# A decoder layer on one core: every engine walks the same steps in another order, and four more unread transposes are made at the start

## The chip, the cores and the metric

The kernel runs on one core of one Trainium2 chip. Its time is the device time of one execution in microseconds (us), and the median of several executions is what is compared. The engines are called as the profile calls them: PE is TensorE (matrix products and transposes), PEld its loading of weights, DVE is VectorE, ACT is ScalarE, POOL is GpSimd, SP is SyncE, which here only starts transfers. Each engine works through its own list of instructions in order and waits on semaphores that the others raise.

## The reference

The input is 2048 tokens (16 sequences of 128) of 256 features, and a context of the same size. Three blocks follow each other, each on the layer-normed stream and added back to it:

```
x = x + attention(layernorm(x))         # 16 heads, latent of 72, causal, keys and values shared by the heads
x = x + sigmoid(layernorm(x)) * wkv     # wkv: forward and backward decaying scans over the context
x = x + experts(layernorm(x))           # 8 experts of width 512, the best two of each token, gated silu
```

In the attention, `q = x @ Wd_w`, scores are `q @ Wdkv` over the shared latent `Wdkv`, the softmax runs over 128 keys under a causal mask, and `y = attn @ Wdkv` goes through `out_w`. In the experts, each token's two experts are chosen by its router scores, and only the chosen products are needed. All arrays are fp32.

## The kernel before, in words

The 16 sequences make four groups of four. For each group the first norm's output is transposed (steps `tx.1`), keys (`kt`) and values (`va`, `vb`) are made, and queries (`q.k.i`) for two sequences at a time in five parts. The attention is cut into 64 units, each one sequence and four heads. Unit n passes through seven steps on four engines: `S.n` (scores on TensorE, row maxima on VectorE, four exps on ScalarE), `N.n` (reciprocals on VectorE, the multiplication with them on GpSimd), `T.n` (four transposes on TensorE, the copy on ScalarE) and `Y.n` (the product with the values on TensorE, the copy to `ZT` on VectorE, a repacking transfer on SyncE). There are two banks for scores, one for transposed probabilities and one for the mixed values, so that `T.n+1` waits for the copy of `T.n`, and `Y.n+1` for the copy of `Y.n`. When a sequence's four units are packed, `O.b.0` to `O.b.3` project it (line 903; the last sequence is projected head by head, line 888).

Beside this run the scans over the context for each group and half (`w1` to `w8`, `wa`; `w1.0.0` is the first and needs a decay table that GpSimd fills after the weights of the queries are split), ending in `wb` (four transposes on TensorE, a copy on ScalarE). Then, group by group, come the gate (`sig`), the second sum (`x2`), the third norm (`xn.3`, `tx.3`), the router scores (`lg`), the choice (`r1`, `r2`, `ra`), the ranks of the tokens within their experts (`r3`: eleven small products on TensorE, lines 926 and 930, read by VectorE), the gate values (`rw`) and the scatter of token numbers into the experts' lists (`r4`: indirect transfers that GpSimd starts, line 1769).

Once three groups are scattered, VectorE plans the first five tiles of 256 tokens (`p1.0` to `p3.0`), GpSimd loads their token lists (`gtk`) and the first tile's weights (`gw`) and gathers rows (`lxg`), TensorE transposes them (`tg`), and the experts' products begin: `up.j.n` (24 products, each operand split into a high and a low part, three products for one), `si`, `hd`, `sh` for the hidden values, `dn.j`, and `ao.j`, the adding of a tile's rows to the output. `sw.j.k` makes the high and low parts of a tile's weights on ScalarE and VectorE. There are 16 such tiles and seven of 128 tokens, whose products are not split. The adds of all tiles go one behind the other, each waiting for the one before to have landed.

What sets the order: each engine's program loops over a string of step names (`SYNC_STEPS`, `TENSOR_STEPS`, `VECTOR_STEPS`, `SCALAR_STEPS`, `GPSIMD_STEPS`). An engine does nothing ahead of its list, so a step that waits holds back all that stands behind it. A further list, `STEPS`, gives the counts that the semaphores wait for.

The places that matter below: `transpose_xn` calls `idle_products`, transposes of the identity whose result nobody reads; `copy_queries` (line 1103), which waits for TensorE's query products, and whose count lets TensorE overwrite the bank two parts later; `ctx_exp` (line 1123), which waits for the decay table; `load_first_w`, which waits until all `wb` transposes are done.

```
ac.wait_ge(s_d0, 1)                            # ctx_exp, w1
pe.wait_ge(s_qp, q_tiles(k, i - 2))            # queries, k == 0 and i > 1
po.wait_ge(s_wb, total["wb"])                  # load_first_w, gw
```

Of the kernel before, what the change touches and what calls it, by code (L numbers as in the profile page):

```python
# [89 lines left out]
def gathered(j):  # L90
# [100 lines left out]
    ctx.0 q.0.0 q.0.1 q.0.2 q.0.3 q.0.4 q.1.0 q.1.1 ctx.1 q.1.2 q.1.3 q.1.4 Y.1 Y.3 q.2.0 q.2.1 Y.5 Y.7 q.2.2 q.2.3 q.2.4 ctx.2 Y.9 Y.11 Y.13 Y.15  # L191
    q.3.0 q.3.1 Y.17 q.3.2 q.3.3 q.3.4 q.4.0 q.4.1 Y.19 ctx.3 Y.21 Y.23 q.4.2 q.4.3 q.4.4 Y.25 xd.0.0.4 Y.27 Y.29 Y.31 q.5.0 q.5.1 q.5.2 Y.33 q.5.3
    out.0.0.4 q.5.4 q.6.0 Y.35 q.6.1 Y.37 Y.39 q.6.2 q.6.3 q.6.4 q.7.0 Y.40 Y.41 Y.42 Y.43 Y.44 Y.45 Y.46 Y.47 xd.1.0.4 q.7.1 Y.48 q.7.2 q.7.3 q.7.4
    Y.49 Y.50 owh out.1.0.4 Y.51 Y.52 Y.53 Y.54 Y.55 Y.56 Y.57 Y.58 Y.59 ltk.3 ltk.4 xd.2.0.4 lw.1.1 lw.2.1 lw.1.2 xd.3.0.2 lw.2.0 lw.1.0 xd.3.2.2
    lw.2.2 lw.3.0 out.2.0.4 out.3.0.2 out.3.2.2 lw.3.1 lw.3.2 lw.4.1 lw.4.0 lw.5.0 lw.6.0 ltk.5 ltk.6 lw.5.1 lw.6.1 lw.4.2 lw.5.2 ltk.7 ltk.8 ltk.9
    lw.7.0 lw.6.2 lw.7.1 lw.8.0 lw.8.1 ltk.10 ltk.11 ltk.12 ltk.13 lw.7.2 lw.9.0 lw.9.1 ltk.14 lw.10.1 lw.8.2 lw.10.0 lw.11.1 lw.9.2 lw.10.2 lw.11.0
    ltk.15 lw.12.1 ltk.16 lw.12.0 lw.13.0 lw.11.2 lw.12.2 ltk.17 ltk.18 lw.13.1 lw.14.1 lw.13.2 lw.14.0 ltk.19 ltk.20 ltk.21 lw.15.0 lw.15.1 lw.17.0
    lw.16.0 lw.14.2 lw.15.2 lw.17.1 ltk.22 lw.18.0 lw.16.2 lw.16.1 lw.17.2 lw.18.1 lw.19.1 lw.18.2 lw.19.2 lw.19.0 lw.20.2 lw.20.1 lw.21.1 lw.20.0
# [7 lines left out]
    T.14 Y.13 T.15 Y.14 S.18 T.16 Y.15 S.19 Y.16 S.20 tx.1.2.0.4.0 q.3.2 T.17 S.21 q.3.3 Y.17 O.2.0 tx.1.2.0.4.1 q.3.4 O.2.1 T.18 S.22 O.2.2 wb.1.1
    S.23 kt.2 O.2.3 T.19 Y.18 O.3.0 T.20 q.4.0 O.3.1 O.3.2 T.21 Y.19 S.24 q.4.1 O.3.3 S.25 S.26 T.22 Y.20 q.4.2 T.23 Y.21 q.4.3 S.27 Y.22 T.24 q.4.4
    Y.23 q.5.0 S.28 Y.24 T.25 S.29 Y.25 O.4.0 T.26 S.30 va.2 O.4.1 O.4.2 O.4.3 O.5.0 T.27 Y.26 S.31 Y.27 T.28 S.32 q.5.1 T.29 Y.28 T.30 O.5.1 Y.29
    tx.3.0.0.4.0 S.33 O.5.2 O.5.3 T.31 Y.30 tx.3.0.0.4.1 S.34 S.35 q.5.2 Y.31 T.32 lg.0.0.4.0 lg.0.0.4.2 q.5.3 S.36 S.37 wb.2.0 r3.0.0.4 Y.32 T.33
# [17 lines left out]
    w8.0.1.3 S.8 Y.3 N.7 S.9 Y.4 w3.1.0 S.10 bn.1.3.0.2 agg.1.3.0.4 Y.5 N.8 N.9 Y.6 w4.1.0 w5.1.0 N.10 Y.7 nmb.1.2.0.4 S.11 S.12 Y.8 w8.1.0.0 w8.1.0.1
    w8.1.0.2 w1.1.1 w2.1.1 w8.1.0.3 w3.1.1 N.11 N.12 S.13 w4.1.1 w5.1.1 Y.9 Y.10 S.14 N.13 S.15 N.14 N.15 w8.1.1.0 S.16 Y.11 w8.1.1.1 N.16 Y.12 S.17
    w8.1.1.2 Y.13 vb.1 N.17 Y.14 S.18 Y.15 w8.1.1.3 S.19 Y.16 add.0 N.18 S.20 N.19 tx.1.2.0.4.0 w1.2.0 w2.2.0 w3.2.0 Y.17 S.21 w4.2.0 N.20 w5.2.0 N.21
    tx.1.2.0.4.1 w8.2.0.0 S.22 w1.2.1 w2.2.1 w3.2.1 w8.2.0.1 S.23 w8.2.0.2 w8.2.0.3 bn.2.0.0.0 Y.18 Y.19 S.24 w8.2.1.0 add.1 N.22 N.23 bn.2.0.0.2  # L230
# [1682 lines left out]
```

## Time and profile before

| | us |
|---|---|
| median of three runs | 571.36 |
| the three runs | 566.57, 572.0, 571.36 |
| the profiled execution | 570.25 |
| its span, first to last instruction | 568.6 |
| TensorE busy in the span | 522.9 (92%) |
| VectorE, ScalarE, GpSimd busy | 362.2, 330.3, 317.5 |
| mean granted TensorE clock | 0.966 of full speed |

A page of the profile gives busy times and shares by engine and the costliest groups of instructions. The windows cut the span into stretches and give for each how long the engines were busy, the granted clock (1.00 is full speed, 0.50 is half) and the share of the transfer engines. The timeline lists instructions by start, with the idle time of the engine before them and what ended it. The chain of waits follows the execution back from its last instruction; where it says "another core or an unknown queue", the engine waited for something whose release no record shows.

### The profile page before, as it was taken

Reading aid. Unit: us, or ns where it says so; the run is one execution under the profiler, and the core shown is the slowest. Engines: PE = TensorE matmul, PEld = TensorE weight load, DVE = VectorE, ACT = ScalarE, POOL = GpSimd, SP = SyncE. Lnnn points to the kernel's source line nnn. Section 1 sums busy time; section 2 is a strip of 40 time slices with the busy share of each in tenths; the row PEclk is TensorE's granted clock in tenths of the full one; section 3 lists DMA queues with packets and bytes.
Section 4 is the critical chain, followed back from the end, with each engine's and each line's share of the span. In section 5 each row is a group of like instructions: output and inputs, shape, how many; then the busy total and the mean of one; then the engine's idle time right before and its main releaser. Section 6 shows DMA issues by size and latency. Waiting matters only on the chain.

```text
span 568.6 us, 10632 instructions
## 1 busy us (share of the span) xinstructions
PE 522.9 (92%) x3546; PEld 456.1 (80%) x3546; DVE 362.2 (64%) x745; ACT 330.3 (58%) x947; POOL 317.5 (56%) x277
## 2 busy tenths in 40 slices
PE   7789999999999999999986898998999999999992
PEld 7776887788778877878764666887999999999991
DVE  3788885897757686654766536787768776743010
ACT  4667757667677557565664035656666864853220
POOL 3757559464452445664486652653687647754333
PEclk9999999999999999999999869797999999999997
DMA  7630330222321232121461146854789888989910
GB/s 213 226 116 25 103 106 31 84 77 72 113 78 43 67 104 85 45 60 34 132 163 26 30 132 215 277 137 94 208 258 223 260 212 224 279 277 270 294 12 2
DMA packets 53222, 76.84 MB, mean 135 GB/s; under 512 B 10174, under 2 KB 41663, under 8 KB 52839
## 3 DMA queue, kind: packets, MB, share of 16 engines
q1 hardware_dynamic: 43322, 65.09, 36.1%
q0 software_dynamic: 9040, 10.93, 10.0%
q8 instruction: 28, 0.46, 0.3%
q10 hardware_dynamic: 804, 0.15, 0.1%
q14 instruction: 28, 0.22, 0.1%
HBM read 49.28 MB, written 9.49 MB: 103 GB/s over the span
## 4 chain that ended last, share of the span: by engine, by line
PE 55%; DVE 15%; issue 7%; ACT 6%; DMA 6%; POOL 4%; another core or an unknown queue 4%; POOLq 1%; SPq 0%; ACTq 0%; DVEq 0%
PE P L782 17%; PE P L875 8%; PE PO L782 7%; PE PO L903 6%; PE P L858 6%; DMA out<-Y,TK 4%; PE P L866 3%; ACT EB L1110 2%; DVE arena L1365 2%; PE P L854 2%; DVE cxa L1370 2%; PE P L919 2%; DVE small L1324 2%; DVE arena L1363 2%
## 5 line engine op out<-in xcount | busy, mean ns | idle before, releaser
L1726 POOL TENSOR_TENSOR EB<-EB,small 128x512 f32<-128x512 f32 x64 | 72.0, 1138 | 95.0 <-DVE small L1328 94.9
L1110 ACT ACTIVATE EB<-P,small 128x128 f32<-128x128 f32 x256 | 90.6, 376 | 29.9 <-DVE small L1324 19.8
L782 PE MATMUL P<-GT,WF 128*128 128x256 f32 x768 | 99.5, 291 | 4.5 <-DVE GT L1259 2.2
L782 PEld LDWEIGHTS P<-GT,WF 128*128 128x128 f32 x768 | 96.9, 199 | 5.2 <-DVE GT L1259 3.8
L1819 POOL DMA_INDIRECT out<-Y,TK x39 | 67.9, 1741 | 56.5 <-ACT Y L1204 26.5
L1115 ACT ACTIVATE PT<-P 128x512 f32<-128x512 f32 x64 | 38.6, 603 | 63.5 <-PE P L866 49.7
L875 PE MATMUL P<-PT,V 128*72 128x512 f32 x128 | 67.9, 613 | 6.5 <-DVE ZT L1339 6.5
L858 PEld LDWEIGHTS P<-KT,qT 72*128 72x128 f32 x512 | 68.1, 194 | 6.6 <-issue 2.9
L1339 DVE COPY ZT<-P 72x512 f32<-72x512 f32 x64 | 43.2, 676 | 44.2 <-PE P L875 44.2
L858 PE MATMUL P<-KT,qT 72*128 72x128 f32 x512 | 68.5, 277 | 0.6 <-DMA qT<-qP 0.6
L903 PE MATMUL PO<-Ow,zP 128*128 128x256 f32 x270 | 66.7, 390 | 0.0
L903 PEld LDWEIGHTS PO<-Ow,zP 128*128 128x128 f32 x270 | 51.2, 197 | 12.0 <-issue 6.0
L1783 POOL DMA_INDIRECT cxa<-xd,TK x39 | 47.0, 1206 | 20.6 <-issue 10.2
L1110 ACT ACTIVATION_READ_ACCUMULATOR EB<-P,small 128x1 f32 x256 | 55.1, 215 | 0.0
L782 PE MATMUL PO<-WF,HR 128*128 128x256 f32 x384 | 51.7, 293 | 3.0 <-DVE HR L1259 1.9
L782 PEld LDWEIGHTS PO<-WF,HR 128*128 128x128 f32 x384 | 49.3, 200 | 3.6 <-issue 3.6
L1324 DVE TENSOR_REDUCE small<-P 128x4 f32<-128x512 f32 x64 | 42.3, 672 | 14.2 <-PE P L858 13.1
L866 PEld LDWEIGHTS P<-ident,EB 128*128 128x128 f32 x256 | 30.8, 144 | 19.2 <-issue 11.2
L866 PE MATMUL P<-ident,EB 128*128 128x128 f32 x256 | 39.9, 279 | 3.7 <-ACT PT L1115 3.6
L1103 ACT ACTIVATE qP<-P,small 128x256 f32<-128x256 f32 x72 | 31.1, 486 | 18.4 <-PE P L782 13.1
L1769 POOL DMA_INDIRECT xs<-TKS,SL x32 | 32.0, 999 | 17.2 <-issue 9.0
L854 PE MATMUL P<-maskr,identr 128*128 128x512 f32 x64 | 34.8, 544 | 5.0 <-ACT EB L1110 4.5
(242 smaller groups left out, 949.0 us busy)
## 6 DMA issues: line engine op xcount, KB each, us to landing
WR<-wf SPq DMA_DIRECT2D x27, 512.0 KB, 5.2
arena<-wf SPq DMA_DIRECT2D x24, 512.0 KB
qT<-qP SPq DMA_DIRECT2D x72, 128.0 KB
WS<-wf SPq DMA_DIRECT2D x12, 512.0 KB, 5.8
zP<-ZT SPq DMA_DIRECT2D x80, 72.0 KB
zP<-ZT SPq DMA_DIRECT2D x80, 36.0 KB
X<-x SPq DMA_DIRECT2D x4, 512.0 KB, 5.9
cxa<-ctxin SPq DMA_DIRECT2D x4, 512.0 KB, 4.9
```

What stands on the lines that cost most here:

```text
L782: r = e.matmul(o, lt(a), rt_(b), start=start and n == 0, stop=stop and n == 2, skip_group_check=skip)
L854: e.matmul(S[:, :], identr[:, :], maskr[:, :, :].rearrange("p a b -> p (a b)"), start=True, stop=False, skip_group_check=True)
L858: p = e.matmul(S[:, 128 * j:128 * j + 128], qT[k % 2][:, 4 * hq + j, c:c + 128], KT[g % 2][:, r:r + 128], start=False, stop=True, skip_gro ...
L866: p = e.transpose(PTB[:, 128 * j:128 * j + 128], EB[n % 3][:, j, :], ident[:, :])
L875: e.matmul(YB[0:L, :], V[g % 2][:, b % GB, :], PT[n % 2][:, :], start=True, stop=True).then_inc(s_Y, 1)
L903: p = e.matmul(o, zP[b // NB % 2][:, m, 128 * (b % NB):128 * (b % NB) + 128], Ow[:, m, :], start=m == 0, stop=m == NQ - 1)
L1110: e.activation(EB[i][:, j, :], S[:, 128 * j:128 * j + 128], ACT.Exp, bias=NM[i][:, j:j + 1], accum_out=SM[i][:, j:j + 1]).then_inc(s_exp, 1)
L1324: e.tensor_reduce(NM[n % 3], SB[n % 2][:, :].rearrange("p (h s) -> p h s", h=4), AX.X, ALU.max, negate=True).then_inc(s_max, 1)
L1339: e.tensor_copy(ZT[buf][:, :, c:c + 128], YB[0:L, :].rearrange("p (h t) -> p h t", h=4)).then_inc(s_z, 1)
L1726: e.tensor_tensor(EB[i][:, :, :], EB[i][:, :, :], SM[i].unsqueeze(2).broadcast_to([128, 4, 128]), ALU.mult).then_inc(s_prob, 1)
L1783: e.indirect_dma_start(XG[i][:, a_, :], None, xd[0:(TN * 3 // 4, TN + 1)[phase(j)], :], bass.IndirectOffsetOnAxis(ap=TK[:, j, a_, 0:1].bit ...
L1819: e.indirect_dma_start(outr, bass.IndirectOffsetOnAxis(ap=TK[:, j, a_, 0:1].bitcast(i32), axis=0), Y[j % 2][:, a_, :], None, bounds_check= ...
```

## The change

The five strings of step names are permuted; each holds the same steps as before, every one once. `STEPS` is untouched. The call `idle_products(80)` ahead of the first norm's first transpose becomes `idle_products(84)`. Of the tables a few rows:

```diff
 TENSOR_STEPS = """
-    tx.1.0.0.4.0 tx.1.0.0.4.1 q.0.0 q.0.1 q.0.2 q.0.3 q.0.4 kt.0 q.1.0 va.0 S.0 q.1.1 S.1 q.1.2 S.2 S.3 tx.1.1.0.4.0 T.0 S.4 S.5 T.1 Y.0 tx.1.1.0.4.1
...
+    tx.1.0.0.4.0 tx.1.0.0.4.1 q.0.0 q.0.1 q.0.2 q.0.3 kt.0 q.0.4 q.1.0 va.0 S.0 S.1 q.1.1 tx.1.1.0.4.0 q.1.2 S.2 S.3 T.0 tx.1.1.0.4.1 q.1.3 S.4 S.5
...
             def transpose_xn(kind, g, b0, nb, k):
                 if (kind, g, k) == (1, 0, 0):
-                    idle_products(80)
+                    idle_products(84)
                 pe.wait_ge(s_xn, 2 * nth("xn", kind, g, b0, nb - 2))
```

Three places show what moves. The first is ScalarE's list right behind the first two evictions of the transposed norm (`xnTa`). `qP` are the evicted queries from the two banks P0 and P4, L1123 is `w1.0.0`, the rows with L1130 and L1136 are `w2` and `w4`. Before:

```order
L1085 ACTIVATE xnTa<-P3 128x512
L1103 ACTIVATE qP<-P0,small 128x256 x2
L1103 ACTIVATE qP<-P4,small 128x256 x2
L1123 ACTIVATE arena<-cxa 128x4x128
L1130 ACTIVATE cxa<-arena,small 128x512
L1136 ACTIVATE cxa<-arena,small 128x512
L1103 ACTIVATE qP<-P0,small 128x256 x2
```

Now:

```order
L1085 ACTIVATE xnTa<-P3 128x512
L1123 ACTIVATE arena<-cxa 128x4x128
L1103 ACTIVATE qP<-P0,small 128x256 x2
L1103 ACTIVATE qP<-P4,small 128x256 x2
L1103 ACTIVATE qP<-P0,small 128x256 x2
L1130 ACTIVATE cxa<-arena,small 128x512
L1103 ACTIVATE qP<-P4,small 128x256 x2
```

The first exp over the context now stands ahead of all query copies, where it stood behind the first two.

The second place is TensorE's list from the ranks of the third group (`r3.2`, L926 and L930) to the end of the attention. L854 and L858 are `S`, L866 `T`, L875 `Y`, L903 and L888 `O`, L910 `wb`. Before:

```order
L926 MATMUL P<-Mr,Utr 128x32
L930 MATMUL P<-Mr,onem 128x8 x10
L875 MATMUL P<-PT,V 72x512
L903 MATMUL PO<-Ow,zP 128x256 x3
L875 MATMUL P<-PT,V 72x512
L866 MATMUL P<-ident,EB 128x128 x4
L903 MATMUL PO<-Ow,zP 128x256 x4
L875 MATMUL P<-PT,V 72x512
L903 MATMUL PO<-Ow,zP 128x256 x11
L866 MATMUL P<-ident,EB 128x128 x4
L854 MATMUL P<-maskr,identr 128x512
L858 MATMUL P<-KT,qT 128x128 x4
```

Now:

```order
L930 MATMUL P<-Mr,onem 128x8 x10
L854 MATMUL P<-maskr,identr 128x512
L858 MATMUL P<-KT,qT 128x128 x4
L875 MATMUL P<-PT,V 72x512
L866 MATMUL P<-ident,EB 128x128 x4
L875 MATMUL P<-PT,V 72x512
L854 MATMUL P<-maskr,identr 128x512
L858 MATMUL P<-KT,qT 128x128 x4
L854 MATMUL P<-maskr,identr 128x512
L858 MATMUL P<-KT,qT 128x128 x4
L875 MATMUL P<-PT,V 72x512
L903 MATMUL PO<-Ow,zP 128x256 x7
```

The ranks come earlier, and the scores of the last two units (`S.62`, `S.63`) now stand ahead of the projections of sequences 12 and 13, where they stood behind them; the transposes `wb.3.1`, which stood before the ranks, now follow the projection of sequence 13.

The third place is GpSimd's list behind the last scatters of the third group. L1769 are the scatters, L1801 with the rows before it is a load of a tile's token list, L1793 one of weights, L1726 is `N`. Before:

```order
L1769 DMA xs<-TKS,SL 18432x2 x8
L1721 TENSOR_TENSOR small<-small 128x2
L1726 TENSOR_TENSOR EB<-EB,small 128x512
L1800 TENSOR_LOAD PI
L1800 ISA x2
L1801 ISA
L1801 DMA TK<-xs 128x4
```

Now:

```order
L1769 DMA xs<-TKS,SL 18432x2 x6
L1726 TENSOR_TENSOR EB<-EB,small 128x512 x2
L1769 DMA xs<-TKS,SL 18432x2 x4
L1800 TENSOR_LOAD PI
L1800 ISA x2
L1801 ISA
L1801 DMA TK<-xs 128x4
```

The first token lists are now loaded right behind the scatters, ahead of the multiplication `N.62` and of a norm's power (L1721), which stood between.

## Rows read from the trace of the kernel before

**Rows 1.** Windows by stage: stretch, length, busy by engine, granted clock, transfer share, GB/s.
```profile
0.00:57.00 57.00, 47.32 (x341) 41.39 (x342) 39.19 (x78) 37.34 (x116) 34.61 (x48) 1.00 0.46 145
57.00:284.00 227.00, 223.71 (x1407) 181.46 (x1406) 161.86 (x329) 149.14 (x551) 121.00 (x101) 1.00 0.25 77
284.00:352.00 68.00, 55.28 (x265) 40.85 (x266) 37.55 (x126) 28.18 (x96) 42.13 (x46) 0.90 0.36 101
352.00:397.00 45.00, 39.74 (x264) 38.40 (x265) 35.16 (x107) 26.43 (x39) 20.40 (x17) 0.81 0.64 188
397.00:525.40 128.40, 125.66 (x1051) 124.83 (x1049) 84.62 (x104) 80.97 (x130) 84.31 (x56) 1.00 0.88 244
```
**Rows 2.** Timeline of TensorE, start: start, us, instruction, [idle before <- its end].
```profile
1.77 10.32 PE L797 MATMUL P<-ident 128*128 128x128 f32 x80 [1.77 <-POOL ident L1684]
13.65 1.10 PE L808 MATMUL P<-ident,XN 128*128 128x128 f32 x8 [1.57 <-ACT XN L1077]
...
30.59 1.16 PE L858 MATMUL P<-KT,qT 72*128 72x128 f32 x8 [0.56 <-DMA qT<-qP]
```
**Rows 3.** Timeline of ScalarE, start: first query copy and first context exp.
```profile
18.19 0.84 ACT L1103 ACTIVATE qP<-P,small 128x256 f32<-128x256 f32 x2 [2.75 <-PE P L782]
...
20.88 0.63 ACT L1123 ACTIVATE arena<-cxa 128x512 f32<-128x512 f32 x1 [0.41 <-POOL D L1715]
```
**Rows 4.** Timeline of TensorE, from the third group's ranks to the first tile.
```profile
303.68 0.26 PE L926 MATMUL P<-Mr,Utr 128*128 128x32 f32 x1
...
304.91 1.06 PE L875 MATMUL P<-PT,V 128*72 128x512 f32 x2
...
310.97 1.13 PE L875 MATMUL P<-PT,V 128*72 128x512 f32 x2 [3.71 <-DVE ZT L1339]
...
325.84 1.08 PE L866 MATMUL P<-ident,EB 128*128 128x128 f32 x4 [2.80 <-ACT PT L1115]
...
331.63 1.95 PE L875 MATMUL P<-PT,V 128*72 128x512 f32 x2 [0.87 <-DVE ZT L1339]
...
351.87 0.39 PE L782 MATMUL P<-GT,WF 128*128 128x256 f32 x1 [2.17 <-DVE GT L1259]
```
**Rows 5.** Chain of waits: start, us, what; pieces of TensorE work at full clock.
```profile
56.62 1.39 PE P L782 x12
58.01 0.23 PE P L854
58.24 0.89 PE P L858 x8
...
340.78 0.44 PE P L866 x4
341.22 0.87 PE PO L903 x4
342.09 1.73 PE PO L888 x8
343.81 0.86 PE P L875 x2
```
**Rows 6.** Chain of waits: the pieces whose releaser no record shows.
```profile
305.66 3.51 another core or an unknown queue
...
313.02 12.06 another core or an unknown queue
...
377.45 6.56 another core or an unknown queue
```
**Rows 7.** Windows around two drops of the granted clock.
```profile
310.00:316.00 6.00, 5.03 (x15) 3.70 (x16) 5.29 (x25) 0.60 (x1) 5.00 (x5) 0.72 0.15 39
324.00:336.00 12.00, 9.29 (x24) 5.99 (x25) 5.62 (x17) 5.07 (x20) 4.84 (x7) 0.57 0.20 52
```
**Rows 8.** Timeline: first tile's weights, GpSimd's load and ScalarE's first two copies.
```profile
334.15 0.55 POOL L1793 DMA_DIRECT2D arena<-wf  x1 [0.67 <-issue]
...
341.75 1.99 ACT L1175 ACTIVATE WF<-arena 128x1024 fp32r<-128x1024 f32 x2
```

More of the change, by code:

```diff
@@ L190 @@
 SYNC_STEPS = """
[L191 to L198, printed above, removed]
@@ new lines @@
+    out.1.0.4 lw.3.2 lw.3.1 lw.4.1 lw.3.0 lw.4.0 out.2.0.4 out.3.0.2 out.3.2.2 lw.5.0 lw.5.1 ltk.5 ltk.6 ltk.7 lw.6.0 lw.6.1 lw.4.2 ltk.8 lw.5.2
+    lw.7.0 lw.8.0 ltk.9 ltk.10 lw.6.2 lw.7.2 ltk.11 lw.7.1 ltk.12 ltk.13 ltk.14 ltk.15 lw.8.1 lw.9.0 lw.10.0 ltk.16 lw.9.1 lw.8.2 ltk.17 lw.10.1
+    lw.11.0 ltk.18 ltk.19 ltk.20 ltk.21 lw.11.1 lw.9.2 lw.10.2 lw.12.0 lw.12.1 lw.13.1 lw.13.0 lw.14.0 ltk.22 lw.11.2 lw.14.1 lw.12.2 lw.15.0 lw.13.2
+    lw.17.0 lw.15.1 lw.14.2 lw.15.2 lw.16.0 lw.18.0 lw.16.2 lw.17.1 lw.17.2 lw.16.1 lw.19.0 lw.20.0 lw.18.1 lw.18.2 lw.19.1 lw.20.1 lw.19.2 lw.21.0
@@ L206 @@
[L206 to L209, printed above, removed]
@@ L227 @@
[L227 to L230, printed above, removed]
@@ new lines @@
+    tx.1.3.0.4.0 w8.3.0.0 w8.3.0.1 N.36 N.37 Y.34 S.38 S.39 tx.1.3.0.4.1 bn.2.1.0.0 w1.3.1 w2.3.1 w3.3.1 w4.3.1 w5.3.1 S.40 Y.35 N.38 S.41 N.39
+    w8.3.0.2 N.40 Y.36 add.3 w8.3.0.3 Y.37 S.42 N.41 Y.38 bn.2.1.0.2 agg.2.1.0.4 N.42 nr.1.0.4 Y.39 S.43 N.43 S.44 x2.1.0.0.0 S.45 w8.3.1.0 Y.40
+    rw.0.0.4 w8.3.1.1 w8.3.1.2 w8.3.1.3 Y.41 Y.42 N.44 N.45 x2.1.0.2.0 S.46 S.47 bn.3.1.0.0 N.46 N.47 S.48 bn.3.1.0.2 agg.3.1.0.4 nmb.3.1.0.4 Y.43
+    add.4 vb.3 Y.44 S.49 N.48 S.50 Y.45 N.49 Y.46 Y.47 Y.48 S.51 S.52 lgc.1.0.4 N.50 N.51 r1.1.0.4 S.53 r2.1.0.4 ra.1.0.4 Y.49 S.54 N.52 N.53 add.5
@@ new lines @@
+    bn.2.2.0.0 bn.2.2.0.2 agg.2.2.0.4 nr.2.0.4 S.55 Y.50 x2.2.0.0.0 Y.51 x2.2.0.2.0 bn.3.2.0.0 S.56 N.54 bn.3.2.0.2 agg.3.2.0.4 S.57 r3.1.0.4
+    nmb.3.2.0.4 N.55 Y.52 N.56 N.57 rw.1.0.4 S.58 S.59 Y.53 Y.54 N.58 lgc.2.0.4 r1.2.0.4 r2.2.0.4 ra.2.0.4 S.60 Y.55 N.59 r3.2.0.4 Y.56 S.61 rw.2.0.4
+    N.60 N.61 Y.57 p1.0 p2.0 Y.58 Y.59 S.62 S.63 p3.0 add.6 Y.60 bn.2.3.0.0 N.62 N.63 agg.2.3.0.2 Y.61 nr.3.0.2 x2.3.0.0.1 bn.3.3.0.0 agg.3.3.0.2
+    sw.0.0 Y.62 sw.0.1 Y.63 nmb.3.3.0.2 add.7 bn.2.3.2.0 agg.2.3.2.2 tg.0 nr.3.2.2 x2.3.2.2.1 bn.3.3.2.0 agg.3.3.2.2 nmb.3.3.2.2 sw.1.0 tg.1 sw.1.1
@@ L272 @@
+    sh.14.1 tg.16 sh.15.0 dn.13 sw.15.2 si.15.1 tg.17 sh.15.1 si.16.0 si.17.0 dn.14 tg.18 tg.19 dn.15 tg.20 si.18.0 si.19.0 dn.16 dn.17 tg.21 si.20.0
+    tg.22 dn.18 dn.19 dn.20 si.21.0 si.22.0 dn.21 dn.22
 """
 GPSIMD_STEPS = """
[L275 to L276 removed]
```

130 lines of the change are left out of this document (66 added, 64 removed).

## The prediction

> **What bounds the kernel now.** I read the windows by stage first [rows 1]. The reader should see in which stage TensorE has time to give back. From 57 to 284 us it is busy 223.7 of 227.0 us, and from 397 to 525 us 125.7 of 128.4, both at full clock: there it is the bound, and a new order can win at most the 3.3 and 2.7 us of idling. Three stretches are loose: the start (47.3 busy of 57.0, so 9.7 idle), the passage from the attention to the experts (284 to 352 us: 55.3 of 68.0, at a mean clock of 0.90) and the first tiles (352 to 397 us: 39.7 of 45.0, at 0.81). Since nothing is computed that was not computed before, the change can only pay or cost in these.
>
> Then the timeline of TensorE through the passage [rows 4]. Three stops are to be seen: 3.71 us until `Y.58` (VectorE's copy of `Y.57` is late), 2.80 us until `T.61` (ScalarE's copy of `T.60` is late), 2.17 us until the first tile (VectorE's part of `GT` is late). The chain of waits says what made the first two late: pieces whose releaser no record shows [rows 6]. At 305.66 VectorE waits 3.51 us for the ranks, though their products are recorded as begun at 303.68 and the next product at 304.91 [rows 4]; at 313.02 ScalarE waits 12.06 us. Last the clock [rows 7]: after the first stop it is 0.72 in 6 us, after the second 0.57 in 12 us.
>
> **The change part by part.** The sum is made against the profiled execution, 570.25 us, which is 1.1 us under the median of 571.36.
>
> *Four more transposes.* 80 took 10.32 us, 0.129 each, and ended at 12.09; the next product began at 13.65, waiting for ScalarE [rows 2]. Four more are 0.5 us inside 1.57 us of waiting: nothing. Without that cover they would cost the 0.5.
>
> *The start.* ScalarE's first context exp, which ran at 20.88 because the decay table came then, now stands ahead of the first query copy, which ran at 18.19 [rows 3]. That copy cannot begin before 20.88 + 0.63 = 21.51, 3.3 us later. TensorE's third part of queries waits for it, and behind it the keys and the first scores, which began at 30.59 on the landing of the last queries [rows 2]. Against that, VectorE now takes the first two row maxima ahead of the second half's four scans, and ScalarE takes some scan steps later. ScalarE is busy only 37.3 of 57.0 us in this stage [rows 1], so most of the delay can be caught up before TensorE is saturated. Bounds: 3.3 later if nothing is, 2 earlier if the maxima win more. I take +0.5, nearer to the catching up, as ScalarE's 19.7 idle us are six times the delay.
>
> *The attention, 57 to 284 us.* Steps of every kind move by a few us of work each. Its 3.3 us of idling are the most that can be won; I bound a loss by the same. I take 0.
>
> *The passage.* I price TensorE's steps at full clock by [rows 5]: `S` 0.23 + 0.89 = 1.12, `T` 0.44, `Y` 0.86, `O` 0.87 for four records and so 3.9 for a sequence of 18, and 1.73 for each quarter of the last one; the ranks 1.23 from their start to the next product [rows 4]. From the ranks at 303.68 to the first tile at 351.87 are 48.2 us. In them stand the ranks 1.2, seven `Y` 6.0, five `T` 2.2, two `S` 2.2, three sequences 11.7, four quarters 6.9 and three small transpositions 0.9: 31.1. So 17.1 us are lost there: to the stops, and to work at half clock.
>
> In the new order `S.61`, `Y.56`, `T.58` and `wb.3.1` (0.44, priced as `T`) move from ahead of the ranks to behind them: the ranks come 2.9 us earlier, at 300.8, and the stretch grows by 2.9, and by 0.44 for the second tile's transposes, to 34.4. What is lost in it I add up so:
> - the wait for the ranks. VectorE's list still has `Y.56` and `S.61` behind `r3.2`, and TensorE has about 2.4 us of work before it needs them, as it had 2.1 before. Nothing in the order explains the 3.5 us, so I let them recur, with the half clock behind them: 6 us at 0.72 are 1.7 lost. Together 5.2.
> - the second stop goes. `S.62` and `S.63` now stand ahead of the projections of sequences 12 and 13, so their exps and products run while TensorE has 7.8 us of projections. Before, `S.62` came behind these, and TensorE had nothing else to do when `T.60` was late.
> - what is late next is `Y.61`, which stands behind `wb.3.1`: VectorE first adds sequences 12 and 13 to the stream, then copies `Y.60`. 1.0, by the 0.87 us stop at 331.63 [rows 4].
> - then `Y.63`: on ScalarE the two copies of the first tile's weights, 1.99 us [rows 8], now stand between `T.62` and `T.63`. 2.0.
> - then the first tile: `tg.0` is now ahead of the norm's transposes, but `up.0.0` still waits for `GT` as it did for 2.17 us [rows 4]. 2.1.
>
> That is 10.3, so the first tile starts at 300.8 + 34.4 + 10.3 = 345.5 instead of 351.87: **6.4 us earlier**. What each transfer adds: GpSimd's scatters are the same, its token lists now go ahead of `N.62`, which can be held until the scatters have landed, and so `T.62`; the weights' load waits for `wb.3.1`, and `N.63` stands behind it. SyncE's loads of the next weights wait for the last projection as before. Bounds: if the ranks' wait does not recur, 5.2 more is won, 11.6. If a second stop recurs with the half clock behind it (2.8, and 12 us at 0.57 are 5.2), 8.0 is lost again. The weights were copied 7.6 us after their load was started, with ScalarE not waiting [rows 8]; if they really take so long, the copies hold `T.63` some 2 us more. Together 6.4 - 8.0 - 2 = -3.6, a loss.
>
> Here the Trainium skill speaks against moving work about near idle stretches (TensorE: Matmul & The Clock Gate, section "What's actually happening"): the half rate is the array's default, and only activity lifts it. The trace agrees as far as it goes: both drops of [rows 7] follow a stop of 2.8 us or more. What this would do elsewhere is the third rival.
>
> *The first tiles, 352 to 397 us.* Here 5.3 us are idle and 19% of the clock is missing, 8.6 us. The products of tiles 0 and 1 and the second ranks change places only among themselves (`dn.0` now ahead of `up.2.0`). A wait without a recorded releaser stands here too, 6.56 us at 377.45 [rows 6]. I take 0, with 4 either way, by about half of the missing clock.
>
> *The rest.* The experts' 2.7 idle us and a tail whose last eight steps on TensorE are the old ones: 0, at most 1 either way.
>
> Sum: 570.25 + 0.5 - 6.4 = 564.35, rounded **564.4 us**, 1.2% under the median.
>
> **The rivals.**
> 1. *The stops were chance.* The ranks' wait does not recur. For it: it has no recorded cause, and the ranks of the second group show no such piece. Against it: there are three such pieces in 80 us. 564.4 - 5.2 = 559.2.
> 2. *The gain is given back, no change.* The first tile is not held by TensorE but by its inputs: weights that wait for a transpose now placed later, copies of them ahead of `T.63`, multiplications behind token loads. Then `up.0.0` starts near 351 again. For it: GpSimd's queue holds softmax and loads in one line. Against it: in the old order the weights were there before ScalarE came to them [rows 8]. 570.25 + 0.5 = 570.7, and with half of the gain left 567.5.
> 3. *Slower: the head of ScalarE's list.* Place: the first query copy behind the context exp. TensorE then stops for some 3 us after two parts of the queries, and by [rows 7] stops of that length have been followed by half clock. The work from the third part to the first scores I estimate from the 1.39 us of one part [rows 5]: three such parts 4.2, half a one for the values 0.7, the keys about as long as one part, 1.5, and 0.4 of small transposes: 6.8 us, which would take twice as long. Price 3.3 + 6.8 = 10.1 instead of 0.5; with the passage's gain, 564.35 + 9.6 = 574.0. It decides where the start loses more than 6.4 us. For it: the 57 to 284 us stage has no slack that would give it back [rows 1]. Against it: the old order idled 9.7 us in this stage and kept its clock at 1.00 [rows 1], and ScalarE, not TensorE, sets this stage's pace. By that rule of the Trainium skill the clock falls here; no row shows that it does.
>
> **How the numbers follow.** The forecast has 0.45, the chance stops 0.17, the gain given back 0.23, the slow start 0.15. The range leaves out a tenth at each side: at the low end it takes in the first rival with 2 us of the attention's idling, **557**; at the high end the third rival with 1 us more, **575**. About 1%, 5.7 us, is what a measurement of this kernel can tell from no change: the three runs lie 5.4 us apart. Against 571.36 that puts the limits at 565.7 and 577.1. The forecast's own range, 560.5 to 568.5, lies a little more than half under 565.7, which gives 0.27, and the first rival 0.17; with 0.02 of the second, faster is 0.46. Slower takes a part of the third and the end of the second, where stops are added in the attention: 0.12. The rest, 0.42, is no change.
>
> **What would show it.** The first query copy at about 21.5 us, and the start of the second queries' products for the attention (about 57 us before) within 1 us of the old one; the ranks of the third group at about 301 us and the first tile's first product at about 345; one stop of TensorE, not two, between these, and the clock at half for some 3 us there instead of 13. I would be wrong if the clock is at half in the first 57 us, if `T.62` or `T.63` waits more than 3 us for GpSimd or ScalarE, or if the first tiles lose what the passage won.

## The result: 1.0% slower

Over 42 executions each, the kernel before has a median of 569.84 us and the changed one 575.55 us; the ratio is 1.0099, with a 95% interval of 1.0077 to 1.0121. The forecast was 564.4 us, faster, with a range of 557 to 575. The profiled execution of the changed kernel took 573.34 us (span 571.7), 3.1 us more than that of the kernel before; most other executions of it are longer. Ratios leave disturbed executions out; the profiles of three experiments (`n8_early`, `hold_clock`, `start_mended`) are of such executions, and only single stops and what follows them are read from these, no totals.

The windows by stage, with the columns and stretches of [rows 1]:

```profile
0.00:57.00 57.00, 48.54 (x347) 43.83 (x348) 34.09 (x68) 35.24 (x112) 30.90 (x48) 0.97 0.46 145
57.00:284.00 227.00, 214.34 (x1327) 174.11 (x1326) 151.83 (x306) 140.88 (x522) 119.92 (x101) 0.98 0.22 68
284.00:352.00 68.00, 62.03 (x343) 47.43 (x341) 45.75 (x156) 36.08 (x127) 45.87 (x47) 1.00 0.42 121
352.00:397.00 45.00, 37.17 (x271) 36.06 (x272) 35.29 (x109) 28.02 (x41) 20.17 (x16) 0.89 0.73 197
397.00:525.40 128.40, 124.51 (x1036) 123.21 (x1035) 85.10 (x104) 80.53 (x130) 79.49 (x54) 1.00 0.84 233
```

The second row is the one to look at: from 57 to 284 us TensorE idles 12.7 us where it idled 3.3, and the clock is no longer full. The third row is the forecast's: the passage idles 6.0 instead of 12.7 us, all at full clock. The timeline of TensorE gives the places that the forecast named and the stops, as in [rows 2, 4]:

```profile
22.38 4.63 PE L782 MATMUL P<-xnTa,Wd 128*128 128x256 f32 x24 [2.70 <-ACT qP L1103]
...
32.86 1.16 PE L858 MATMUL P<-KT,qT 72*128 72x128 f32 x8 [0.67 <-DMA qT<-qP]
...
71.25 1.02 PE L875 MATMUL P<-PT,V 128*72 128x512 f32 x2
76.28 0.65 PE L866 MATMUL P<-ident,EB 128*128 128x128 f32 x4 [4.01 <-POOL EB L1726]
...
312.43 0.28 PE L926 MATMUL P<-Mr,Utr 128*128 128x32 f32 x1 [0.26 <-issue]
...
353.28 3.11 PE L782 MATMUL P<-GT,WF 128*128 128x256 f32 x24
361.59 0.69 PE L808 MATMUL P<-ident,XN 128*128 128x128 f32 x2 [5.20 <-ACT XN L1077]
```

The first scores come at 32.86 (before: 30.59), the ranks at 312.43 (303.68; forecast 300.8), the first tile at 353.28 (351.87; forecast 345.5). From the ranks to the first tile it is 40.85 us, less than the 44.7 forecast, but TensorE arrives 11.6 us later than forecast. Windows around the three stretches of half clock (a clock of 1.00 is 2.4 GHz, 0.50 is 1.2):

```profile
22.00:26.00 4.00, 3.62 (x17) 3.62 (x18) 4.00 (x5) 1.86 (x6) 0.00 (x0) 0.57 0.29 86
77.00:84.00 7.00, 6.07 (x28) 5.68 (x27) 3.93 (x7) 2.84 (x11) 6.84 (x8) 0.51 0.48 147
360.00:371.00 11.00, 8.94 (x41) 8.52 (x42) 6.23 (x20) 5.27 (x8) 1.50 (x2) 0.53 0.81 226
```

Each stands around the end of one of the three stops above. The middle one is new: from 57 to 284 us the clock was 1.00 before [rows 1]. What GpSimd and VectorE did there (timelines; first GpSimd's row, then VectorE's):

```profile
72.37 3.86 POOL L1726 TENSOR_TENSOR EB<-EB,small 128x512 f32<-128x512 f32 x1 [1.71 <-DVE small L1328]
```
```profile
70.93 1.27 DVE L1324 TENSOR_REDUCE small<-P 128x4 f32<-128x512 f32 x2
72.12 0.16 DVE L1328 RECIPROCAL small<-small 128x4 f32<-128x4 f32 x1
72.31 0.69 DVE L1339 COPY ZT<-P 72x512 f32<-72x512 f32 x1
72.92 1.22 DVE L1365 TENSOR_TENSOR_SCAN arena<-D,arena 128x517 f32<-128x517 f32 x1
74.06 0.21 DVE L1328 RECIPROCAL small<-small 128x4 f32<-128x4 f32 x2
74.19 1.20 DVE L1363 TENSOR_TENSOR_SCAN arena<-D,arena 128x517 f32<-128x517 f32 x1
```

`N.8`'s multiplication, some 1.04 us where no scan runs beside it, takes 3.86 and ends 0.84 us behind the second of two scans (L1365 and L1363). VectorE's list has its reciprocals (72.12) behind the maxima of `S.10` and `S.11`, so that they wait for TensorE's `S.11`; and TensorE's list has `T.8` one product (`Y.7`) behind `S.11`. In the old lists `N.8` stood ahead of the maximum `S.11`, and a part of the queries and `S.12` stood between `S.11` and `T.8`.

### The profile page after: what moved, and what is told of

Same layout as the page of the kernel before. It is cut to its first block, busy times and chain, and to the rows that moved or that the text cites. A ratio compares the mean times of both kernels' runs of the same rounds, so it can differ in the third digit from the quotient of the medians.

```text
span 571.7 us, 10654 instructions
## 1 busy us (share of the span) xinstructions
PE 519.4 (91%) x3550; PEld 454.8 (80%) x3550; DVE 356.1 (62%) x745; ACT 328.8 (58%) x947; POOL 314.5 (55%) x277
## 4 chain that ended last, share of the span: by engine, by line
PE 53%; DMA 13%; ACT 9%; issue 8%; DVE 8%; POOL 5%; SPq 2%; POOLq 1%; ACTq 0%; DVEq 0%
PE P L782 14%; PE PO L903 9%; PE P L875 7%; PE P L858 6%; DMA out<-Y,TK 5%; PE PO L782 5%; PE P L866 4%; ACT EB L1110 3%; DMA cxa<-xd,TK 2%; PE P L854 2%; DMA out<-X 2%; POOL out L1819 2%; PE P L919 2%; DVE small L1324 1%; DMA arena<-wd 1%
## 5 line engine op out<-in xcount | busy, mean ns | idle before, releaser
L1726 POOL TENSOR_TENSOR EB<-EB,small 128x512 f32<-128x512 f32 x64 | 75.3, 1188 | 98.1 <-DVE small L1328 97.8
L782 PE MATMUL P<-GT,WF 128*128 128x256 f32 x768 | 98.0, 287 | 1.3 <-issue 1.0
L782 PEld LDWEIGHTS P<-GT,WF 128*128 128x128 f32 x768 | 94.8, 194 | 1.9 <-issue 1.8
L858 PEld LDWEIGHTS P<-KT,qT 72*128 72x128 f32 x512 | 68.2, 194 | 7.7 <-issue 3.8
L875 PE MATMUL P<-PT,V 128*72 128x512 f32 x128 | 66.1, 598 | 6.3 <-DVE ZT L1339 4.8
L858 PE MATMUL P<-KT,qT 72*128 72x128 f32 x512 | 68.4, 277 | 0.7 <-DMA qT<-qP 0.7
L903 PE MATMUL PO<-Ow,zP 128*128 128x256 f32 x270 | 63.3, 379 | 0.8 <-DMA zP<-ZT 0.8
L903 PEld LDWEIGHTS PO<-Ow,zP 128*128 128x128 f32 x270 | 49.7, 190 | 11.2 <-issue 5.7
L1769 POOL DMA_INDIRECT xs<-TKS,SL x32 | 33.5, 1046 | 33.8 <-DVE TKS L1459 24.9
L782 PE MATMUL PO<-WF,HR 128*128 128x256 f32 x384 | 49.2, 285 | 2.6 <-issue 1.8
L782 PEld LDWEIGHTS PO<-WF,HR 128*128 128x128 f32 x384 | 47.0, 191 | 3.5 <-issue 2.9
L866 PEld LDWEIGHTS P<-ident,EB 128*128 128x128 f32 x256 | 29.8, 141 | 24.5 <-issue 15.3
L866 PE MATMUL P<-ident,EB 128*128 128x128 f32 x256 | 38.9, 274 | 9.4 <-ACT PT L1115 5.2
L854 PE MATMUL P<-maskr,identr 128*128 128x512 f32 x64 | 36.1, 564 | 1.2 <-ACT EB L1110 1.1
```

Source lines behind the costliest of these rows:

```text
L782: r = e.matmul(o, lt(a), rt_(b), start=start and n == 0, stop=stop and n == 2, skip_group_check=skip)
L854: e.matmul(S[:, :], identr[:, :], maskr[:, :, :].rearrange("p a b -> p (a b)"), start=True, stop=False, skip_group_check=True)
L858: p = e.matmul(S[:, 128 * j:128 * j + 128], qT[k % 2][:, 4 * hq + j, c:c + 128], KT[g % 2][:, r:r + 128], start=False, stop=True, skip_gro ...
L866: p = e.transpose(PTB[:, 128 * j:128 * j + 128], EB[n % 3][:, j, :], ident[:, :])
L875: e.matmul(YB[0:L, :], V[g % 2][:, b % GB, :], PT[n % 2][:, :], start=True, stop=True).then_inc(s_Y, 1)
L903: p = e.matmul(o, zP[b // NB % 2][:, m, 128 * (b % NB):128 * (b % NB) + 128], Ow[:, m, :], start=m == 0, stop=m == NQ - 1)
```

## The experiments

**1 and 2. One place, two moves.** Both are the new kernel with one change in VectorE's list; `scans_later` leaves `N.8` late but takes the scans away from beside it, `n8_early` leaves the scans and makes `N.8` early.

```diff
 VECTOR_STEPS, scans_later
-Y.6 S.10 S.11 N.8 Y.7 w4.1.0 N.9 N.10 w5.1.0 bn.1.3.0.2 agg.1.3.0.4
+Y.6 S.10 S.11 N.8 Y.7 N.9 N.10 bn.1.3.0.2 w4.1.0 w5.1.0 agg.1.3.0.4
 VECTOR_STEPS, n8_early
-Y.6 S.10 S.11 N.8 Y.7
+Y.6 N.8 S.10 S.11 Y.7
```

> The new kernel with VectorE's two scans w4.1.0 and w5.1.0 moved behind N.9, N.10 and one statistics step; N.8 stays where it is. Theory 2: GpSimd's multiplication N.8 starts at 72.4 as before but takes 1.04 instead of 3.86 us, as no scan runs beside it; TensorE's stop shrinks from 4.0 to about 1.1 us, and no half clock follows: 2.9 + 3.4 = 6.3 won, 569 us, a ratio of 0.999. Rival (the multiplication was long for a reason of GpSimd's own): it takes about 3.9 us again, the stop stays, 575, a ratio of 1.01.

Measured: 569.02 us, ratio 1.0024 (0.9996 to 1.0052). GpSimd's and TensorE's rows there:

```profile
72.87 1.04 POOL L1726 TENSOR_TENSOR EB<-EB,small 128x512 f32<-128x512 f32 x1 [1.68 <-DVE small L1328]
74.41 2.21 POOL L1739 TENSOR_TENSOR cxa<-cxa,arena 128x512 f32<-128x512 f32 x1 [0.49 <-ACT cxa L1130]
```
```profile
73.97 0.66 PE L866 MATMUL P<-ident,EB 128*128 128x128 f32 x4 [1.19 <-POOL EB L1726]
```

The multiplication takes 1.04, the stop 1.19, and no half clock follows; the ranks come at 307.33 instead of 312.43. The addition that now falls under the scans takes 2.21 instead of 1.19. So the scans beside it made the multiplication long: theory 2 is shown, and this one move takes back about three quarters of the loss.

> The new kernel with one step moved: VectorE's reciprocals N.8 stand ahead of the row maxima S.10 and S.11 instead of behind them. Theory 2 (T.8 came late because N.8 stood behind maxima that wait for TensorE, and because GpSimd's multiplication then fell under two scans of VectorE): the multiplication runs at about 71 us and takes 1.0, TensorE's stop of 4.01 us at 72.3 and the 6.8 us of half clock behind it are gone: 4.0 + 3.4 = 7.4 us won, 568 us, a ratio of 0.997. Rival (the stop only moves to the next late step, since ScalarE's exps or VectorE are behind as a whole): under 2 us won, 574 or more, a ratio above 1.006.

Measured: 572.38 us, ratio 1.0053 (1.0022 to 1.0085), between the two theories. `T.8` no longer waits, but TensorE does at the next place, and half clock follows there:

```profile
72.25 0.66 PE L866 MATMUL P<-ident,EB 128*128 128x128 f32 x4
72.66 1.63 PE L782 MATMUL P<-xnTb,Wd 128*128 128x256 f32 x12
76.59 1.65 PE L782 MATMUL P<-xnTb,Wd 128*128 128x256 f32 x6 [2.30 <-ACT qP L1103]
```

`q.2.4` waits for ScalarE's copy of `q.2.3`, which that list has behind two steps of the scans and the exps of `S.11`. What one list gains here, the next list's order holds.

**3 and 4. The start.** `queries_first` undoes the move that the forecast's third rival named; `hold_clock` puts work into the stop.

```diff
 SCALAR_STEPS, queries_first
-tx.1.0.0.4.1 w1.0.0 q.0.0 q.0.1 q.0.2
+tx.1.0.0.4.1 q.0.0 q.0.1 w1.0.0 q.0.2
 queries(k, i), hold_clock
+                if (k, i) == (0, 2):
+                    for _ in range(22):
+                        e.transpose(PTB[:, 0:128], ident[:, :], ident[:, :])
```

> The new kernel with one step moved back: ScalarE's first context exp w1.0.0 stands behind the first two query copies again, as in the old order. Theory 3 (the head of ScalarE's list delays the start): the first copy runs at 18.2 us, TensorE's stop of 2.70 us at 19.7 and the 3.4 us of half clock behind it are gone, the first scores begin at about 30.6 instead of 32.86; 2.3 us won, 573.3 us, a ratio of 1.006. Rival (the context exp was moved ahead because the scans behind it set the pace of the start): the scores' maxima or the keys come later in return, the first scores begin at 32 or after, nothing won, a ratio of 1.01.

Measured: 577.0 us, ratio 1.014 (1.0067 to 1.0213). Theory 3 fell. TensorE, then VectorE, then ScalarE:

```profile
30.50 2.93 PE L782 MATMUL P<-xnTa,Wd 128*128 128x256 f32 x12 [5.65 <-ACT qP L1103]
```
```profile
27.90 1.07 DVE L1306 SCALAR_TENSOR_TENSOR small<-small 128x4 f32<-128x4 f32 x1
```
```profile
29.00 1.09 ACT L1077 ACTIVATE XN<-X,small 128x256 f32<-128x256 f32 x2 [4.53 <-DVE small L1306]
30.00 0.45 ACT L1103 ACTIVATE qP<-P,small 128x256 f32<-128x256 f32 x1
```

The copies come early, and TensorE stops later and longer, 5.65 us, for the copy of `q.0.4`. That stands behind ScalarE's second norm, which waits for `nmb.1.1.0.4` (L1306), which VectorE's new list has behind four scans, where the old one had it behind two. The first scores come at 34.23, later than in the new kernel. So the late head of ScalarE's list cost little: a later wait stood behind it. The rival's outcome came (nothing won), through `nmb.1.1.0.4`.

> The new kernel with 22 more unread transposes, put where TensorE waits for the first query copy (about 2.6 us of work in a stop of 2.70 us). Theory 4 (the half clock is the price of the stop, apart from the stop itself): TensorE still waits for the copy until 22.4 us, but the clock stays at 1.00 behind it, the 24 products of the next two parts take about 2.9 instead of 4.6 us, the first scores begin at 31.2; 1.7 won, 573.8 us, a ratio of 1.007. Rival (the clock falls there for another reason, or the transposes hold up the products): half clock at 22 to 26 us again, nothing won, a ratio of 1.01.

Measured: 575.31 us, ratio 1.0114 (1.0056 to 1.0173). TensorE, and windows with the columns of [rows 1]:

```profile
19.48 2.56 PE L835 MATMUL P<-ident 128*128 128x128 f32 x22
22.32 3.14 PE L782 MATMUL P<-xnTa,Wd 128*128 128x256 f32 x24 [0.28 <-ACT qP L1106]
...
29.32 2.09 PE L782 MATMUL P<-xnTa,Wd 128*128 128x256 f32 x12 [1.77 <-ACT qP L1106]
```
```profile
22.00:26.00 4.00, 3.72 (x29) 3.41 (x29) 4.00 (x5) 2.94 (x8) 0.35 (x1) 1.00 0.29 88
30.00:41.00 11.00, 10.93 (x53) 9.99 (x52) 8.08 (x12) 4.02 (x11) 1.34 (x2) 0.53 0.16 45
```

The clock held, 1.00 instead of 0.57, and the 24 products took 3.14 instead of 4.63, as theory 4 expected. That agrees with the Trainium skill (TensorE: Matmul & The Clock Gate, section "What's actually happening"), that activity is what lifts the clock. But that the 22 transposes held it isn't shown: in `n8_early`, which has the new kernel's lists up to there, the clock held too, behind the same stop left empty:

```profile
22.59 3.14 PE L782 MATMUL P<-xnTa,Wd 128*128 128x256 f32 x24 [2.69 <-ACT qP L1103]
```
```profile
22.00:26.00 4.00, 3.41 (x26) 3.26 (x27) 4.00 (x5) 2.94 (x8) 0.16 (x2) 1.00 0.26 78
```

Either way little is won: TensorE waits longer for the same `q.0.4`, 1.77 instead of 0.78 in both, and the first scores come at 32.35 and 32.40 instead of 32.86. In `hold_clock` half clock follows that second wait, in `n8_early` it does not. So the half clock at the start cost the first scores some 0.5 us, as TensorE was not what the others waited for.

**5 to 8. Which half of the order does what.** The lists were cut at the set of steps that the old kernel had begun by 284 us; one order rules inside the set, the other outside. In `old_new_old` a second cut stands at the first tile's products.

```diff
 TENSOR_STEPS around the cut, old_then_new against the kernel before; the other four lists are cut likewise
-T.52 Y.50 S.55 Y.51 S.56 S.57 Y.52 T.53 T.54 wb.3.1 Y.53
+T.52 Y.50 S.55 Y.51 S.56 Y.52 T.53 S.57 T.54 S.58 S.59 Y.53
 GPSIMD_STEPS, old_then_new_2 against old_then_new
-x2.2.0.2.0 r4.0.0.4.1.0 r4.0.0.4.1.2 N.53 N.54
+x2.2.0.2.0 N.53 N.54 r4.0.0.4.1.0 r4.0.0.4.1.2
```

> The old order for every step that the old kernel had begun by 284 us, the new order for the rest. Theory 1 (the new order loses in the start and the attention and wins in the passage, and the two are independent): the start and the attention are the old ones, the passage loses about 6 us instead of 17, the rest costs 1.7 more; 570 - 10.7 + 1.7 = 561 us, a ratio of 0.984 to the kernel before. Rival (the passage went well in the new kernel only because TensorE came to it late, when the other engines had caught up): 567 to 570, a ratio of 0.995 or more, with stops of 2 us and more and half clock in the passage again.

Measured: 573.28 us, ratio 1.0081 (1.0045 to 1.0116), with a flaw of the cut: GpSimd's list had four scatters ahead of `N.53`, and TensorE stopped 5.05 us for it at 286, half clock behind. So this run doesn't decide between the theories.

> The same cut the other way: the new order for the same set of steps, the old order for the rest. Theory 1: the start and the attention lose their 11.7 us and nothing is won back in the passage; 581.5 us, a ratio of 1.02. Rival (what is lost ahead of the passage is mostly slack that the passage takes up, whatever its order): 575, a ratio of 1.01.

Measured: 582.96 us, ratio 1.023 (1.0167 to 1.0294): theory 1. The loss lies ahead of the cut: `S.56` starts at 293.50, in the old kernel at 281.62.

> The old order up to 284 us and the new one behind it, with one flaw of the cut mended: GpSimd's multiplications N.53 and N.54 stand ahead of its four scatters, as they did in the old order. Theory 1: the 5.05 us stop at 286 and the 10.2 us of half clock behind it, which neither full order has, are gone; 573.3 - 5.0 - 5.1 = 563 us, a ratio of 0.990, the passage is won and the long stop in the first tiles stays. Rival (the passage needs the new order ahead of it too): other stops of 2 us and more come in the passage, 569 or more, a ratio of 1.00.

Measured: 568.75 us, ratio 1.0007 (0.9969 to 1.0045). With the flaw mended the first tile starts at 347.38, 4.5 us earlier than in [rows 4], but no gain over the old kernel shows in the time: theory 1 holds for the loss and fails for the gain.

> The old order up to 284 us (with N.53 and N.54 in their old place), the new order from there to the first tile's products, the old order again behind. Theory A: the passage loses 7 us as in the second mixed kernel instead of 17, and nothing is given back behind it: 569.8 - 5 to 10 = 560 to 565 us, a ratio of 0.982 to 0.992. Theory B: a typical execution of the old order does not have both stops, so the new passage wins 0 to 3 us: 567 to 570, a ratio of 0.995 to 1.000.

Measured: 570.23 us, ratio 0.9989 (0.9948 to 1.0029): theory B; a gain of up to 3 us lies within the interval. First tile at 347.82.

**9 to 11. The unchanged kernels again.** Is the old passage of [rows 4] typical?

> The kernel before, unchanged, profiled again. Theory A (the two stops of the passage belong to the old order): a stop of 3 to 4 us at Y.58 near 311 us and one of 2 to 3 us at T.61 near 326 us again, with 13 us at half clock. Theory B (they are chance of the execution, pieces of 3 to 4 us without a releaser that fall now here, now there): one or both are gone, or stand elsewhere, and the third group's ranks to the first tile take 8 us less than 48.2, some 40 us.

> As the run before it, a third profile of the unchanged kernel. Theory A: both stops again. Theory B: of the two, one or none.

Measured (574.53 and 573.1 us, both longer than the median): the stop of 3.71 us at `Y.58` is 0.70 and 0.66, that of 2.80 at `T.61` is 1.72 in both, and the clock from 324 to 336 us is 0.57 in both, as in [rows 7]. So the second stop belongs to the old order and the first does not. From the ranks to the first tile it is 43.3 us, between theory A's 48.2 and theory B's 40. TensorE of the first of them:

```profile
311.34 1.05 PE L875 MATMUL P<-PT,V 128*72 128x512 f32 x2 [0.70 <-DVE ZT L1339]
...
323.45 0.63 PE L866 MATMUL P<-ident,EB 128*128 128x128 f32 x4 [1.72 <-issue]
...
328.81 1.95 PE L875 MATMUL P<-PT,V 128*72 128x512 f32 x2 [1.38 <-DVE ZT L1339]
...
349.97 3.12 PE L782 MATMUL P<-GT,WF 128*128 128x256 f32 x24 [2.17 <-DVE GT L1259]
```

> The changed kernel, unchanged, profiled again. By theory 2 (order and port) the multiplication N.8 takes about 3.9 us again and TensorE stops 4.0 us near 72 us, and half clock follows; the stop of about 5 us in the first tiles, ahead of the last norm, recurs, and none above 1.1 us stands in the passage. If those were chance too, one of them is gone.

Measured: the stop at 76.32 is 4.01 us again, and half clock follows it; the first tiles' stop is 5.39. Against the expectation, a stop of 2.70 at 319.81 stands in the passage, as VectorE waits for the ranks. The stages of the unchanged kernels, from TensorE's first row of the ranks (L926) and of the first tile (`GT,WF`) and from the spans:

| us | start to ranks | ranks to first tile | first tile to the end | span |
|---|---|---|---|---|
| old, three executions | 303.7, 306.7, 306.8 | 48.2, 43.3, 43.3 | 216.7, 222.9, 221.4 | 568.6, 572.9, 571.5 |
| new, two executions | 312.4, 313.1 | 40.9, 44.5 | 218.4, 219.2 | 571.7, 576.7 |
| mean, new less old | +7.0 | -2.2 | -1.6 | +3.2 |

The loss ahead of the ranks stands in every execution. Of the three old passages the one that the forecast rests on is the odd one, 5 us longer than the others. But what it lost there it had gained ahead of the ranks: the old kernel's first tile starts at 351.87, 349.97 and 350.07.

**12. The first tiles.** `up.0.1` fills the 5 us stop ahead of the last norm; the kernel is `scans_later` with

```diff
 TENSOR_STEPS, second_up_early
-up.0.0 tx.3.3.2.2.0 tg.2 tx.3.3.2.2.1 lg.3.0.4.0 lg.3.0.4.2 up.0.1 r3.3.0.4
+up.0.0 up.0.1 tx.3.3.2.2.0 tg.2 tx.3.3.2.2.1 lg.3.0.4.0 lg.3.0.4.2 r3.3.0.4
```

> The kernel with the scans moved later, and TensorE's up.0.1 (24 products, 3.1 us) ahead of the last half's norm transposes instead of behind the router's scores. Theory 5 (the new order's first tiles lose because TensorE has nothing between up.0.0 and the last norm, which takes a chain of VectorE, GpSimd and ScalarE): the stop of 4.78 us at 351 shrinks to under 1.7, the half clock of 13.7 us behind it shrinks to 3.4 or goes; 3.1 + 5.1 to 6.8 won, 559 to 561 us, a ratio of 0.983 to 0.986. Rival (the router of the last group then comes later, and the work behind it stops instead): 566 or more, a ratio of 0.995 or more.

Measured: 575.77 us, ratio 1.014 (1.008 to 1.0199), 1.2% worse than `scans_later`: the rival. TensorE:

```profile
357.22 0.44 PE L808 MATMUL P<-ident,XN 128*128 128x128 f32 x2 [2.31 <-ACT XN L1077]
...
366.31 0.40 PE L926 MATMUL P<-Mr,Utr 128*128 128x32 f32 x1 [3.42 <-DVE small L1433]
```

The stop shrinks from 4.78 to 2.31, but behind the router's scores TensorE has nothing left while VectorE chooses the experts, and stops 3.42 for that.

**13 to 16. The start mended, and all together.**

```diff
 start_mended: SCALAR_STEPS as in queries_first, and VECTOR_STEPS
-w3.0.0 w4.0.0 w5.0.0 nmb.1.1.0.4
+w3.0.0 nmb.1.1.0.4 w4.0.0 w5.0.0
 both_mended: start_mended and scans_later in one
 both_old_tail: both_mended, the old order from the first tile's products on
 both_xd_first: both_mended, and SYNC_STEPS
-lw.1.0 ltk.3 ltk.4 lw.1.1 lw.2.1 xd.3.0.2
+lw.1.0 xd.3.0.2 ltk.3 ltk.4 lw.1.1 lw.2.1
```

> The kernel with the first context exp moved back, and one step more moved: VectorE's nmb.1.1.0.4, which lets ScalarE make the second norm's rows, stands behind two of the four scans again instead of behind all four. Theory 6 (the start is held by that step: ScalarE's norm waits for it, the copy of q.0.4 stands behind the norm, and TensorE's q.1.0 needs the bank that the copy frees): TensorE's stop of 5.65 us at 24.9 shrinks to about 1.7, the first scores begin at 30.6 to 31 instead of 32.86 in the new kernel; 2.3 us won against the new kernel, 573.3 us, a ratio of 1.006. Rival (something else holds the second norm, such as ScalarE's own list): first scores at 32.5 or later, 1.010 or more.

Measured: 577.67 us, ratio 1.0114 (1.0052 to 1.0176). The stop for `q.0.4` shrinks to 1.52 as expected, but the first scores come at 32.82, held by the queries' transfers. TensorE of this kernel, and of `both_xd_first`, which has the same lists up to there:

```profile
32.82 2.08 PE L858 MATMUL P<-KT,qT 72*128 72x128 f32 x8 [3.96 <-DMA qT<-qP]
```
```profile
30.16 1.16 PE L858 MATMUL P<-KT,qT 72*128 72x128 f32 x8 [1.31 <-DMA qT<-qP]
```

So the start is mended by order and then spread by when the transfers land: 30.16, 30.76, 32.82 and 33.60 in four kernels with the same start.

> The mended start and the scans moved later in one kernel. If both losses are separate and carry to the end: 569.0 - 2.3 = 566.7 us, a ratio of 0.998; the first scores at 30.6 to 31, no stop above 1.3 us and no half clock between 57 and 100 us, the third group's ranks at about 305. Rival (what the start wins is lost again at the next wait of the attention): 569 or more, a ratio of 1.002 or more.

Measured: 573.95 us, ratio 1.0025 (0.9984 to 1.0066), beside a kernel before of 571.98 on that chip. This is in the rival's range, but its mechanism wasn't tested, since the start was not won: the first scores come at 33.60, the ranks at 310.70 instead of the 305 expected. The stop at `T.8` is 1.19 again, without half clock from 57 to 100 us.

> The kernel with both mended, and the old order again for every step that the old kernel had not begun when its first tile's products started. Theory 7 (the new order of the tiles and experts loses some 2 us against the old one: from the first tile to the end 216.7 us in the old kernel and 218.4 in the new): 1.7 us better than with the new tail, 565 us, a ratio of 0.995. Rival (the two orders of the tail are worth the same): 566.7, a ratio of 0.998 as with both mended.

Measured: 571.59 us, ratio 1.0007 (0.9971 to 1.0043). Theory 7 expected 0.995, outside the interval; a difference to `both_mended` isn't shown either.

> The kernel with both mended, and SyncE's store of the first half norm xd.3.0.2 issued ahead of the token lists and of two weight loads instead of behind them. Theory 8 (the long stop in the first tiles comes from that store: ScalarE may not overwrite the norm's rows before they have landed, 2.75 us of its wait): the store is issued 4 us sooner, ScalarE's norm runs 2.3 us sooner, TensorE's stop of about 5 us shrinks to about 2.9 and the 10 us of half clock to 3.4 to 7; 2.3 + 1.7 to 3.4 won against both mended, 561 to 563 us, a ratio of 0.988 to 0.991. Rival (the transfer takes as much longer, beside the weights, as it is issued sooner, or the weights come later in return): nothing won, 0.997 or more.

Measured: 570.0 us, ratio 0.9981 (0.9935 to 1.0027). The stop in the first tiles is 3.01 us, near the 2.9 expected, but without the move, in `both_mended`, it was 3.56 and not 5, and 10.2 us of half clock stay behind it. The ratio is the rival's. It is the best of these and not told apart from the old kernel.

## Why the prediction was wrong, step by step

- **The four transposes:** 11.20 us for 84, inside the wait for ScalarE, which shrank from 1.57 to 0.79. Right.
- **The start, +0.5:** the first copy came at 21.51 as said, the first scores 2.3 us later than before, within the bounds. The term was mis-sized by 1.8 (by the means of the executions, 1.65 us later and mis-sized by 1.2). The third rival's mechanism happened, a stop of 2.70 us with half clock behind it, and the clock at half in the first 57 us was one of the forecast's signs of being wrong; but it cost a quarter of its 10.1, as the work behind was waiting for `nmb.1.1.0.4` anyway. That its 574.0 lies near the 573.3 measured is chance: it put the loss into the start.
- **The attention, 0 with 3.3 either way: this step failed.** With 2.9 us of work taken from ahead of the ranks and the start 2.3 later, the ranks should have come at 303.1; they came at 312.43, so the attention lost 9.3 us; by the means of the five executions of the two kernels (first scores to ranks 5.4 us longer, with 2.9 of work taken out) it lost 8.2. "I bound a loss by the same" was wrong: idle time bounds what can be won, and nothing of that kind bounds what can be lost. TensorE idled 3.3 us of 227 there in the old order and 12.7 in the new. `scans_later` shows what some 5 us of it are: GpSimd's multiplication under two scans, 2.8 us of stop, and the half clock behind. The rest, some 4 us, stands in stops of about a us at `T` and `Y` steps, such as 1.43 at 238.35 and 1.14 at 262.07; they recur in the second execution of the new kernel and in `scans_later`, so the order sets them, but they weren't undone one by one, and their causes stay open.
- **The price was in the trace of before.** At 83.52 GpSimd's timeline has two such multiplications that take 4.66 us, where two take 2.04 at 67.28, with two scans at 84.00 and 85.14 on VectorE; no product waited for them (first GpSimd's rows, then VectorE's). The Trainium skill states the rule behind it (SBUF — State Buffer, section "Who interferes with whom"): a VectorE instruction with two inputs in SBUF contends with a GpSimd instruction that reads SBUF, and what they contend for is an exclusive lock. The traces agree: with the scans, whose inputs are `D` and `arena`, beside it and without them the multiplication takes 3.86 against 1.04 us.

```profile
67.28 2.04 POOL L1726 TENSOR_TENSOR EB<-EB,small 128x512 f32<-128x512 f32 x2 [5.43 <-DVE small L1328]
83.52 4.66 POOL L1726 TENSOR_TENSOR EB<-EB,small 128x512 f32<-128x512 f32 x2 [4.94 <-DVE small L1328]
```
```profile
84.00 1.22 DVE L1365 TENSOR_TENSOR_SCAN arena<-D,arena 128x517 f32<-128x517 f32 x1
85.14 1.20 DVE L1363 TENSOR_TENSOR_SCAN arena<-D,arena 128x517 f32<-128x517 f32 x1
```

- **The passage, -6.4:** the parts came out as said or better. The second stop went; `Y.61` waited 1.03 (forecast 1.0), `Y.63` 0.87 (2.0), the first tile 1.64 in two pieces (2.1), and the ranks' wait, counted as 5.2, did not recur in this execution. 6.5 us were lost instead of 10.3 (40.85 less the 34.4 of work), and the passage took 7.3 us less than in [rows 4]. But that baseline holds for one execution: two more have 43.3 us there instead of 48.2. The first rival, that the stops were chance, was right of the ranks' wait (in the new kernel it is absent in one execution and there in the other), but its effect was on the old kernel: the gain shrinks, it doesn't grow. With the old attention ahead, the first tile starts 2.2 to 4.5 us earlier than in the three old executions, but the time shows nothing of it (0.9989 and 1.0007): the second rival's outcome, though not its reason, as `up.0.0` did not start near 351. Where those us go behind the first tile stays open.
- **The first tiles, 0 with 4 either way:** 218.4 us from the first tile to the end against 216.7; over the executions, 1.6 less. Within the bounds.

Between the forecast's gain of 5.9 us and the 3.1 us lost in the profiled executions lie 9.0 us, to rounding: 1.8 of the start, 9.3 of the attention, 1.7 behind the first tile, less 3.9 that the passage won more. (The forecast's places 300.8 and 345.5 leave out its own 0.5 for the start.) The medians lie 5.7 us apart, and the profiles do not show the other 2.6. The sign was decided by the stage that was taken as full and so as safe.

## What to carry to other kernels

A stage in which the bounding engine is 99% busy has little to win from a new order and much to lose: bound the loss by going through the waits of the new lists (what stands right behind what it waits for), not by the idle time. Look for pairs on VectorE and GpSimd whose times already lengthen each other in the trace, and see where the new order puts them side by side ahead of a product. Price a stop from more than one execution before counting its removal as a gain.
